# First low parts of x on GpSimd, absolute values and mixing copies on ScalarE, and four transfers issued later

## Chip, cores, metric

One Trainium2 chip; the program runs on all 8 cores, each on its own 16 of the 128 batch rows, with no exchange between cores. The metric is device time in microseconds (us) of the slowest core. Engine names in the rows: PE is TensorE (PEld its weight loads), DVE is VectorE, ACT is ScalarE, POOL is GpSimd, SP is SyncE, which here only issues DMAs.

## What is computed

```python
# x: (128 batch, 64 channels, 1024 steps) float32; four index vectors of 128
x = x + _L0_cond_ref(x, len, ...)      # causal long convolution per channel, masked by len[b], plus D*x
x = x + _L1_cond_ref(x, A1, B1, id1)   # low rank: (x B1[id]^T) A1[id]^T, rank 16, over the 1024 steps
x = x + _L2_cond_ref(x, A2, B2, id2)   # low rank again, 64 adapters
x = x + _L3_cond_ref(x, W, bias, id3)  # 64x64 channel mix with bias, chosen by id3
# the convolution's taps:
#   dtA = (-exp(log_A_real) + 1j*A_imag) * exp(log_dt);  Cs = (C0+1j*C1)*(exp(dtA)-1)/A
#   K[h, l] = 2 * Re( sum_n Cs[h,n] * exp(dtA[h,n]*l) )
```

## The kernel before

Each core has 16 batch rows (B), 64 channels (H) and 1024 steps (L). Values that need float32 accuracy go through TensorE as two float16 parts: a high part (a ScalarE copy that rounds) and a low part (a VectorE subtraction).

**Taps.** VectorE first works out the parameters of all channels (`parameters()`, some fifty small operations, each mostly waiting for the one before). Then the 64 channels are handled in four groups g = 0 to 3 of 8, 16, 20 and 20 channels. For a group, `turns(g)` on VectorE makes the phases in turns, reduced by rounding, with absolute values where a cosine is wanted (L591 for the whole `cu`, L595 for 64 rows of `tv`). `trig(g)` on ScalarE takes the sines, `decay(g)` the exponentials of `decay_arguments(g)`. `tables(g)` on VectorE multiplies them, `kernel_products(g)` on TensorE (L776, L780) makes the taps, `high_k` and `low_k` split them, and `store_k` writes them to DRAM (`k_rows`), from where SP loads each channel back as a Toeplitz tile `toep` (L304), eight slots ahead of use.

**Convolution.** 16 chunks n of 4 channels. TensorE runs `convolve(2n)`, `convolve(2n+1)` (L805) and `turn_x(n)` (L819). ScalarE copies the low product (`low_y`), VectorE adds and masks it in (`keep`, L656 and L659), ScalarE takes the high part of the new x (`high_x1`), VectorE the low one (`low_x1`, L663). `turn_x(n)` waits for `low_x1(n-1)`. The input itself is split by `high_x` (ScalarE, L377) and `low_x` (VectorE, L649), 8 channels at a time. Groups 2 and 3 of the taps are made between the chunks: `kernel_products(2)` stands behind `turn_x(0)` in TensorE's order, `kernel_products(3)` behind `turn_x(3)`; `turns(3)` follows `low_x1(1)` on VectorE.

**Adapters.** From chunk 4 on, TensorE also turns the gathered rows of B and A (`turn_b`, `turn_a`) and multiplies them (`join(k)`, chunks 6, 8, 10, 12). VectorE copies the result into the mixing matrix (`keep_mix(k)`, L690, eight small copies); the matrix's template comes from a 512 KB DMA of 2048 pieces. ScalarE's `high_b`, `high_at`, `high_a` and VectorE's `low_b`, `low_at`, `low_a` split the operands. `low_b(k)` stands in front of `low_x1(n)` on VectorE.

**Tail.** After chunk 15, for each of 8 pairs of batch rows, TensorE turns x back, applies both low-rank layers and the channel mix, and SP stores the rows.

Every engine runs its instructions in the order written. GpSimd's order is: a memset, the gathers of B for quads 0 and 1, eight gathers of W, the gathers of A for quads 0 and 1, a load of x, two memsets, then the later gathers and loads, and one subtraction (`iwl`, L357).

Of the kernel before, what the change touches and what calls it, by code (L numbers as in the profile page):

```python
# [17 lines left out]
H = 64  # L18
# [3 lines left out]
N = 64  # L22
# [171 lines left out]
def program(nc, x_back, par, d_skip, consts, ids, b_tab, a_tab, w_tab, out):  # L194
    V, S, PE, GP = nc.vector, nc.scalar, nc.tensor, nc.gpsimd
    with ExitStack() as ctx:
# [18 lines left out]
        decay_args, turns_u, turns_v = sem("decay_args"), sem("turns_u"), sem("turns_v")  # L215
# [66 lines left out]
        with nc.Block() as block:  # L282
            @block.sync
            def _(sp):
# [39 lines left out]
            def _(gp):  # L324
# [22 lines left out]
                gather_quad(a_tab, m.a_s, 0, a_gathered, None)  # L347
                gather_quad(a_tab, m.a_s, 1, a_gathered, None)
# [19 lines left out]
            def _(act):  # L368
# [53 lines left out]

                def low_y(n):
# [10 lines left out]
                high_x(0)  # L434
# [18 lines left out]
                for n in range(CHUNKS):  # L453
# [548 lines left out]
```

## Time and profile before

| | us |
|---|---|
| median of 3 runs (lowest to highest) | 204.95 (204.6 to 205.64) |
| the profiled execution | 204.56 |
| its slowest core's span (core 6) | 202.7 |
| spans of all cores | 194.0 to 202.7 |
| VectorE busy, core 6 | 141.0 (70%) |
| TensorE busy, core 6 | 131.9 (65%) |
| ScalarE busy, core 6 | 85.0 (42%) |

The span runs from a core's first to its last instruction; the 1.86 us beside it are outside. Busy time is a sum over the whole span and does not say which engine holds the others up: that is read from the order of events and from the waits, stage by stage.

### The profile page before, as it was taken

The page shows a single profiled execution, that of the slowest core. Times are in us where ns is not written, and L with a number is a line of the kernel's source. Part 1 is how long each engine was busy: PE and PEld are TensorE (multiplying, and loading weights), DVE is VectorE, ACT ScalarE, POOL GpSimd, SP SyncE. Part 2 cuts the span into 40 slices and gives each one's busy share as a digit, 9 for nine tenths or more (in the row PEclk, how much of TensorE's full clock was granted, in tenths as well). Part 3 has the DMA queues.
Part 4 walks back from the last instruction along what each step waited for, and adds up shares of the span by engine and source line. Part 5 has one row for each costly group of instructions (what it writes and reads, how often), then busy time and mean ns, then how long its engine had stood idle before and what let it go on. Part 6 is the DMA issues. An engine that isn't in the chain of part 4 may idle for free.

```text
span 202.7 us, 6692 instructions; the slowest of 8 cores (194.0 to 202.7 us)
## 1 busy us (share of the span) xinstructions
PE 131.9 (65%) x2960; PEld 110.1 (54%) x2960; DVE 141.0 (70%) x281; ACT 85.0 (42%) x120; POOL 22.5 (11%) x27
## 2 busy tenths in 40 slices
PE   0000101901945826979599895999999769999982
PEld 0000101801835725978499784999988756655730
DVE  3899887999518988267559796358777646775751
ACT  2236064074113771662651541534465224454441
POOL 1377710100100000011010112000000000000000
PEclk9999999995578995899889996589999979999999
DMA  4999858969999791689947974345700000243234
GB/s 86 247 313 289 232 162 200 231 187 229 231 244 234 209 223 28 147 193 204 225 127 230 243 208 117 81 123 148 178 3 6 3 0 3 103 177 138 107 126 184
DMA packets 13886, 32.55 MB, mean 161 GB/s; under 512 B 6242, under 2 KB 6434, under 8 KB 13858
## 3 DMA queue, kind: packets, MB, share of 16 engines
q1 hardware_dynamic: 9874, 25.85, 49.3%
q0 software_dynamic: 1840, 6.03, 9.9%
q10 hardware_dynamic: 2144, 0.25, 1.0%
q8 instruction: 23, 0.38, 0.8%
q14 instruction: 5, 0.04, 0.1%
HBM read 27.63 MB, written 4.49 MB: 158 GB/s over the span
## 4 chain that ended last, share of the span: by engine, by line
PE 50%; DVE 28%; issue 8%; ACT 6%; another core or an unknown queue 4%; DMA 1%; ACTq 1%; DVEq 0%
PE ps L805 21%; PE ps L839 5%; PE ps L885 4%; PE ps L819 3%; PE ps L831 3%; PE ps L940 3%; PE ps L934 2%; PE ps L948 2%; PE ps L854 2%; PE ps L897 2%; DVE ps L659 2%; DVE y L656 2%; DVE x L663 2%; PE ps L906 1%
## 5 line engine op out<-in xcount | busy, mean ns | idle before, releaser
L805 PE MATMUL ps<-xhl,toep 64*128 64x64 f16 (+11 forms) x2048 | 64.1, 221 | 12.7 <-issue 12.5
L805 PEld LDWEIGHTS ps<-xhl,toep 64*128 64x128 f16 x2048 | 59.0, 101 | 18.1 <-issue 15.2
L776 PE MATMUL ps<-k_v,k_u 128*32 128x32 f32 x128 | 2.6, 244 | 47.6 <-DVE k_v L611 47.6
L776 PEld LDWEIGHTS ps<-k_v,k_u 128*32 128x32 f32 x128 | 2.1, 153 | 48.2 <-DVE k_v L611 25.6
L432 ACT ACTIVATE x<-ps 128x512 f16<-128x512 f32 x16 | 9.6, 597 | 31.2 <-DVE ps L659 28.5
L428 ACT ACTIVATE y<-ps 128x512 f32<-128x512 f32 x16 | 9.5, 592 | 24.4 <-PE ps L805 24.4
L656 DVE TENSOR_TENSOR y<-ps,y 128x512 f32<-128x512 f32 x16 | 11.0, 688 | 12.5 <-ACT y L428 12.4
L679 DVE SCALAR_TENSOR_TENSOR a_hl<-work,a_hl 64x1024 f16<-64x1024 f32 x8 | 9.8, 1219 | 6.7 <-ACT a_hl L421 6.3
L663 DVE TENSOR_TENSOR x<-ps,x 128x512 f16<-128x512 f32 x16 | 11.0, 686 | 4.7 <-ACT x L432 4.6
L819 PE MATMUL ps<-xhl,reverse 128*64 128x256 f16 x128 | 11.5, 306 | 2.2 <-DVE x L663 2.2
L659 DVE COPY_PREDICATED ps<-mask,y 128x512 f32<-128x512 uint8 x16 | 11.2, 700 | 1.6
L483 ACT ACTIVATE toep<-ps 128x1024 f16<-128x1024 f32 x8 | 8.2, 1024 | 7.6 <-PE ps L885 7.6
L377 ACT ACTIVATE xhl<-x_back 128x1024 f16<-128x1024 f32 x8 | 8.4, 1048 | 6.2 <-DMA x_back<-in_x_back 6.2
L649 DVE TENSOR_TENSOR xhl<-x_back,xhl 128x1024 f16<-128x1024 f32 x8 | 10.9, 1361 | 0.0
L739 DVE CAST toep<-ps 128x1024 f16<-128x1024 f32 x8 | 9.8, 1225 | 1.4 <-PE ps L885 1.4
L326 POOL DMA_INDIRECT b_s<-in_b_tab,idx x4 | 4.3, 1064 | 49.1 <-PE ps L831 42.0
L839 PE MATMUL ps<-const,work 128*128 128x64 f32 x64 | 9.7, 313 | 0.0
L839 PEld LDWEIGHTS ps<-const,work 128*128 128x128 f32 x64 | 9.1, 226 | 1.0 <-issue 1.0
L419 ACT ACTIVATE a_hl<-work 64x1024 f16<-64x1024 f32 x8 | 8.4, 1056 | 2.8 <-issue 2.6
L885 PE MATMUL ps<-ident,x 128*128 128x128 f16 x128 | 9.3, 230 | 0.0
L496 ACT ACTIVATE toep<-ps,wn 128x512 f32<-128x512 f32 x8 | 5.5, 688 | 7.4 <-PE ps L942 7.4
L885 PEld LDWEIGHTS ps<-ident,x 128*128 128x128 f16 x128 | 8.5, 104 | 0.1
(122 smaller groups left out, 234.2 us busy)
## 6 DMA issues: line engine op xcount, KB each, us to landing
toep<-k_rows SPq DMA_DIRECT2D x64, 272.0 KB, 4.9
out<-toep SPq DMA_DIRECT2D x8, 512.0 KB, 2.7
x_back<-in_x_back SPq DMA_DIRECT2D x5, 512.0 KB, 8.2
x_back<-in_x_back POOLq DMA_DIRECT2D x3, 512.0 KB, 7.1
mix<-in_consts SPq DMA_DIRECT2D x1, 512.0 KB
const<-in_consts SPq DMA_DIRECT2D x1, 384.0 KB, 6.6
par_in<-in_par SPq DMA_DIRECT2D x1, 160.0 KB, 2.3
k_rows<-khl ACTq DMA_DIRECT2D x8, 20.0 KB, 7.7
```

What stands on the lines that cost most here:

```text
L428: S.activation(m.y[:, n % 2, :, :], conv_part(n, 1), ACT.Copy).then_inc(y_low, 1)
L432: S.activation(by_time(m.x1h, n), x_in_time, ACT.Copy).then_inc(x1h_ready, 1)
L649: V.tensor_tensor(m.xl[:, n % XHS, :, :], m.x_back[:, n % XBS, :, :], m.xh[:, n % XHS, :, :], ALU.subtract).then_inc(xl_ready, 1)
L656: V.tensor_tensor(m.y[:, n % 2, :, :], conv_part(n, 0), m.y[:, n % 2, :, :], ALU.add).then_inc(y_ready, 1)
L659: V.copy_predicated(x_in_time, m.mask[:].rearrange("p j b h -> p (j b) h"), m.y[:, n % 2, :, :]).then_inc(x1_ready, 1)
L663: V.tensor_tensor(by_time(m.x1l, n), x_in_time, by_time(m.x1h, n), ALU.subtract).then_inc(x1l_ready, 1)
L679: V.scalar_tensor_tensor(m.a_hl[0:HALF, p, :], m.a_s[own, p // 2 % 2, :], A_SCALE, m.a_hl[own, p, :], ALU.mult, ALU.subtract).then_inc(al_ ...
L739: V.tensor_copy(m.xn[:, p % 2, 1, :], turned(1)).then_inc(xn1_ready, 1)
L805: last = PE.matmul(to, m.toep[rows, q % TS, cols, part], xs, start=(d == 0 and part == 0), stop=(d == LAGS - 1 and part == 0))
L819: last = PE.matmul(x_turns[HALF * a:HALF * (a + 1), side], m.reverse[:, side, :], m.xhl[:, slot, part, first:first + 2, JB * a:JB * (a + 1 ...
L839: last = PE.matmul(turned_a[:, j, :, :], m.a_s[:, k % 2, j * P:(j + 1) * P], const(m, "ident_a").rearrange("p (b l r) -> p b l r", b=4, l= ...
L885: last = PE.matmul(turned(b)[:, j * P:(j + 1) * P], m.x1[:, j, 2 * p + b, :, :].rearrange("p s h -> p (s h)"), m.ident[:], start=True, sto ...
```

## The change

Four edits in one. (1) The two absolute values in `turns(g)` leave VectorE; `trig(g)` takes them on ScalarE with `Abs`, between its sines. (2) `low_x(0)` and `low_x(1)` leave VectorE; GpSimd makes them, as its first work after the memset, and ScalarE's `high_x(1)` moves up to right behind `high_x(0)`. (3) `keep_mix(k)` moves from VectorE to ScalarE, in front of `high_b` of the same chunk. (4) The template's DMA moves from SP to GpSimd's queue, where it waits for chunk 0 to be finished; the gathers of B and A for quad 1 and the x loads behind them wait for chunk 1. The zero pad of `k_rows` is issued earlier on SP.

```diff
             # SP
                 sp.dma_start(m.x_back[:, 0, :, :], ...)
+                sp.wait_ge(zeros_ready, 1)
+                sp.dma_start(m.k_rows[:, 0:P, :].rearrange("h z s -> h (z s)"), m.zeros[0:H, :]).then_inc(pad_stored, 16)
                 sp.dma_start(m.const[:, NFIRST:NCONST], ...)
...
-                sp.dma_start(m.mix[:].rearrange("k p c n -> k (p c) n"), consts[:, COL["mix"]]...).then_inc(mix_loaded, 16)
-                sp.wait_ge(zeros_ready, 1)
-                sp.dma_start(m.k_rows[:, 0:P, :] ...)
             # GpSimd
                 GP.memset(m.zeros[:], 0.0).then_inc(zeros_ready, 1)
+                for n in range(2):
+                    gp.wait_ge(xh_ready, n + 1)
+                    GP.tensor_tensor(m.xl[:, n, :, :], m.x_back[:, n, :, :], m.xh[:, n, :, :], ALU.subtract).then_inc(xl_ready, 1)
                 gp.wait_ge(idx_ready, 1)
                 gather_quad(b_tab, m.b_s, 0, b_gathered, None)
-                gather_quad(b_tab, m.b_s, 1, b_gathered, None)
...
                 gather_quad(a_tab, m.a_s, 0, a_gathered, None)
+                GP.memset(m.ath[:], 0.0).then_inc(at_cleared, 1)
+                GP.memset(m.atl[:], 0.0).then_inc(at_cleared, 1)
+                gp.wait_ge(x1l_ready, 1)
+                gp.dma_start(m.mix[:].rearrange("k p c n -> k (p c) n"), consts[:, COL["mix"]]...).then_inc(mix_loaded, 16)
+                gp.wait_ge(x1l_ready, 2)
+                gather_quad(b_tab, m.b_s, 1, b_gathered, None)
                 gather_quad(a_tab, m.a_s, 1, a_gathered, None)
                 load_x_back(5)
-                GP.memset(m.ath[:], 0.0).then_inc(at_cleared, 1)
-                GP.memset(m.atl[:], 0.0).then_inc(at_cleared, 1)
             # ScalarE
                 def trig(g):
-                    act.wait_ge(turns_u, 2 * g + 2)
-                    S.activation(su, tu, ACT.Sin, ...)
-                    S.activation(cu, cu, ACT.Sin, ...)
-                    act.wait_ge(turns_v, g + 1)
-                    S.activation(tv, tv, ACT.Sin, ...)
+                    act.wait_ge(turns_u, g + 1)
+                    S.activation(su, tu, ACT.Sin, scale=-TWO_PI).then_inc(trig_done, 1)
+                    S.activation(cu, tu, ACT.Abs).then_inc(folded, 1)
+                    act.wait_ge(turns_v, g + 1)
+                    S.activation(tv[0:N], tv[0:N], ACT.Abs).then_inc(folded, 1)
+                    act.wait_ge(folded, 2 * g + 1)
+                    S.activation(cu, cu, ACT.Sin, scale=-TWO_PI, bias=const(m, "half_pi")).then_inc(trig_done, 1)
+                    act.wait_ge(folded, 2 * g + 2)
+                    S.activation(tv, tv, ACT.Sin, scale=-TWO_PI, bias=const(m, "phase")).then_inc(trig_done, 1)
...
+                def keep_mix(k):
+                    if k == 0:
+                        act.wait_ge(mix_loaded, 16)
+                    act.wait_ge(g_done, k + 1)
+                    for b in range(4):
+                        p, own = 2 * k + b // 2, 2 * R * (b % 2)
+                        for row in (2 * own, 2 * own + 2 * R):
+                            S.activation(m.mix[row:row + R, p, :, own + R:own + 2 * R],
+                                         ps_g[2 * R * b:2 * R * b + R, R * b:R * (b + 1)].unsqueeze(1).broadcast_to([R, 2, R]),
+                                         ACT.Copy, scale=1 / A_SCALE).then_inc(mix_ready, 1)
...
                 high_x(0)
+                high_x(1)
                 act.wait_ge(consts_loaded, 16)
...
                 trig(1)
-                high_x(1)
                 high_k(1)
...
                     high_x1(n)
                     for k in range(QUADS):
+                        if n == JOIN[k]:
+                            keep_mix(k)
                         if n == TURN_B[k]:
                             high_b(k)
             # VectorE
                 def turns(g):
...
                     V.scalar_tensor_tensor(tu, rounded, MAGIC, tu, ALU.subtract, ALU.subtract).then_inc(turns_u, 1)
+                    dve.wait_ge(turns_u, g + 1)
                     step_of(V.tensor_tensor(tv, over_channels(m, 1, g), over_steps(m, "step_c", g), ALU.mult))
-                    dve.wait_ge(turns_u, 2 * g + 1)
-                    V.scalar_tensor_tensor(cu, tu, -1.0, tu, ALU.mult, ALU.max).then_inc(turns_u, 1)
                     settle()
                     link(V.tensor_scalar(rounded, tv, MAGIC, None, ALU.add))
-                    link(V.scalar_tensor_tensor(tv, rounded, MAGIC, tv, ALU.subtract, ALU.subtract))
-                    V.scalar_tensor_tensor(tv[0:N], tv[0:N], -1.0, tv[0:N], ALU.mult, ALU.max).then_inc(turns_v, 1)
+                    V.scalar_tensor_tensor(tv, rounded, MAGIC, tv, ALU.subtract, ALU.subtract).then_inc(turns_v, 1)
...
                 def low_x(n):
                     dve.wait_ge(xh_ready, n + 1)
+                    dve.wait_ge(xl_ready, 2)
...
-                low_x(0)
-                low_x(1)
...
-                        if n == JOIN[k]:
-                            keep_mix(k)
```

## Rows read from the trace of the kernel before

**Rows 1.** Cores: span and mean granted TensorE clock.
```profile
core 0: 200.7 us, clock 0.904
core 6: 202.7 us, clock 0.906
```
**Rows 2.** Timeline, VectorE, core 6, 9 to 50 us: start, duration, operation.
```profile
9.18 0.43 DVE L588 SCALAR_TENSOR_TENSOR k_tu<-k_rounded,k_tu 128x256 f32<-128x256 f32 x1
...
20.44 0.42 DVE L603 TENSOR_TENSOR k_su<-k_su,par 128x256 f32<-128x256 f32 x1
...
22.37 1.22 DVE L649 TENSOR_TENSOR xhl<-x_back,xhl 128x1024 f16<-128x1024 f32 x1
23.51 0.69 DVE L580 TENSOR_TENSOR k_eu<-par,const 128x512 f32<-128x512 f32 x1
...
26.24 0.23 DVE L615 TENSOR_TENSOR khl<-ps,khl 128x64 f16<-128x64 f32 x1 [1.45 <-ACT khl L397]
...
31.16 0.67 DVE L603 TENSOR_TENSOR k_su<-k_su,par 128x512 f32<-128x512 f32 x1
...
36.04 1.21 DVE L649 TENSOR_TENSOR xhl<-x_back,xhl 128x1024 f16<-128x1024 f32 x1
37.17 0.82 DVE L586 TENSOR_TENSOR k_tu<-par,const 128x640 f32<-128x640 f32 x1
...
42.89 0.81 DVE L580 TENSOR_TENSOR k_eu<-par,const 128x640 f32<-128x640 f32 x1
```
**Rows 3.** Timeline, ScalarE, core 6, 8 to 31 us: as above.
```profile
8.23 1.06 ACT L377 ACTIVATE xhl<-x_back 128x1024 f16<-128x1024 f32 x1 [6.20 <-DMA x_back<-in_x_back]
...
14.70 0.26 ACT L437 ACTIVATE work<-work 128x64 f32<-128x64 f32 x1
14.87 0.24 ACT L438 ACTIVATE work<-work 128x64 f32<-128x64 f32 x1
...
25.96 0.24 ACT L397 ACTIVATE khl<-ps 128x64 f16<-128x64 f32 x1 [7.32 <-remote]
...
28.57 1.28 ACT L381 ACT_TABLE_LOAD   x1
29.86 0.63 ACT L381 ACTIVATE k_su<-k_tu 128x512 f32<-128x512 f32 x1
30.40 0.71 ACT L382 ACTIVATE k_cu<-k_cu,const 128x512 f32<-128x512 f32 x1
```
**Rows 4.** Timeline, GpSimd, core 6.
```profile
120.77 2.11 POOL L357 TENSOR_TENSOR iwl<-iw,iwh 64x1024 f16<-64x1024 f32 x1 [8.49 <-ACT iwh L401]
```
**Rows 5.** Timeline, VectorE, core 6, while GpSimd subtracts.
```profile
121.58 2.38 DVE L649 TENSOR_TENSOR xhl<-x_back,xhl 128x1024 f16<-128x1024 f32 x1
```
**Rows 6.** Timeline, TensorE, core 6: the last wait for tables, a gap.
```profile
49.84 0.76 PE L776 MATMUL ps<-k_v,k_u 128*32 128x32 f32 x40 [9.28 <-DVE k_v L611]
...
58.45 0.82 PE L805 MATMUL ps<-xhl,toep 64*128 64x128 f16 x30 [2.77 <-issue]
```
**Rows 7.** Timeline, VectorE, core 6, chunk 2 begins.
```profile
62.78 0.81 DVE L586 TENSOR_TENSOR k_tu<-par,const 128x640 f32<-128x640 f32 x1
...
70.02 0.69 DVE L656 TENSOR_TENSOR y<-ps,y 128x512 f32<-128x512 f32 x1
```
**Rows 8.** Timeline, VectorE, core 0: chunk 6.
```profile
101.86 1.71 DVE L690 TENSOR_SCALAR mix<-ps 16x32 f32<-16x32 f32 x8
104.04 1.23 DVE L668 TENSOR_TENSOR bt<-ps,bt 128x1024 f16<-128x1024 f32 x1 [0.47 <-ACT bt L405]
```
**Rows 9.** Timeline, ScalarE, core 0: chunk 6.
```profile
101.98 0.60 ACT L432 ACTIVATE x<-ps 128x512 f16<-128x512 f32 x1 [0.69 <-DVE ps L659]
102.98 1.02 ACT L405 ACTIVATE bt<-ps 128x1024 f16<-128x1024 f32 x1 [0.40 <-PE ps L831]
```
**Rows 10.** Timeline, TensorE, core 0: `turn_x(8)`.
```profile
112.26 0.63 PE L819 MATMUL ps<-xhl,reverse 128*64 128x256 f16 x8 [0.26 <-DVE x L663]
```
**Rows 11.** Busy by stretch, core 6: engines, PE clock, DMA share, GB/s.
```profile
60.00:75.00 15.00, 9.28 (x276) 7.79 (x272) 13.31 (x19) 9.02 (x12) 0.00 (x0) 0.93 0.92 222
```

More of the change, by code:

```diff
@@ L214, in program @@
         d_ready, ident_ready, reverse_ready = sem("d_ready"), sem("ident_ready"), sem("reverse_ready")
-        decay_args, turns_u, turns_v = sem("decay_args"), sem("turns_u"), sem("turns_v")
+        decay_args, turns_u, turns_v, folded = (sem(n) for n in ("decay_args", "turns_u", "turns_v", "folded"))
         trig_done, decay_done, weighed, tables_ready = (sem(n) for n in ("trig_done", "decay_done", "weighed", "tables_ready"))
@@ L293, in _ @@
                     sp.dma_start(m.x_back[:, n, :, :], x_back[:, n * BANK_CH:(n + 1) * BANK_CH, :]).then_inc(first_x_back_loaded[n], 16)
-                sp.dma_start(m.mix[:].rearrange("k p c n -> k (p c) n"),
-                             consts[:, COL["mix"]].unsqueeze(1).broadcast_to([P, 2 * PAIRS, 4 * R])).then_inc(mix_loaded, 16)
-                sp.wait_ge(zeros_ready, 1)
-                sp.dma_start(m.k_rows[:, 0:P, :].rearrange("h z s -> h (z s)"), m.zeros[0:H, :]).then_inc(pad_stored, 16)
                 def load_toeplitz(q):
@@ L347, in _ @@
                 gather_quad(a_tab, m.a_s, 0, a_gathered, None)
+                GP.memset(m.ath[:], 0.0).then_inc(at_cleared, 1)
+                GP.memset(m.atl[:], 0.0).then_inc(at_cleared, 1)
+                gp.wait_ge(x1l_ready, 1)
+                gp.dma_start(m.mix[:].rearrange("k p c n -> k (p c) n"),
+                             consts[:, COL["mix"]].unsqueeze(1).broadcast_to([P, 2 * PAIRS, 4 * R])).then_inc(mix_loaded, 16)
+                gp.wait_ge(x1l_ready, 2)
+                gather_quad(b_tab, m.b_s, 1, b_gathered, None)
                 gather_quad(a_tab, m.a_s, 1, a_gathered, None)
                 load_x_back(5)
-                GP.memset(m.ath[:], 0.0).then_inc(at_cleared, 1)
-                GP.memset(m.atl[:], 0.0).then_inc(at_cleared, 1)
                 for n in range(CHUNKS - 1):
@@ L379, in trig @@
                 def trig(g):
-                    act.wait_ge(turns_u, 2 * g + 2)
-                    S.activation(group(m.su, g), group(m.tu, g), ACT.Sin, scale=-TWO_PI).then_inc(trig_done, 1)
-                    S.activation(group(m.cu, g), group(m.cu, g), ACT.Sin, scale=-TWO_PI, bias=const(m, "half_pi")).then_inc(trig_done, 1)
+                    su, cu, tu, tv = (group(t, g) for t in (m.su, m.cu, m.tu, m.tv))
+                    act.wait_ge(turns_u, g + 1)
+                    S.activation(su, tu, ACT.Sin, scale=-TWO_PI).then_inc(trig_done, 1)
+                    S.activation(cu, tu, ACT.Abs).then_inc(folded, 1)
                     act.wait_ge(turns_v, g + 1)
-                    S.activation(group(m.tv, g), group(m.tv, g), ACT.Sin, scale=-TWO_PI, bias=const(m, "phase")).then_inc(trig_done, 1)
+                    S.activation(tv[0:N], tv[0:N], ACT.Abs).then_inc(folded, 1)
[3 more added lines that the diff above has]
+                    S.activation(tv, tv, ACT.Sin, scale=-TWO_PI, bias=const(m, "phase")).then_inc(trig_done, 1)
                 def decay(g):
@@ L583, in turns @@
                 def turns(g):
-                    tu, tv, rounded, cu = (group(t, g) for t in (m.tu, m.tv, m.rounded, m.cu))
+                    tu, tv, rounded = (group(t, g) for t in (m.tu, m.tv, m.rounded))
                     link(V.tensor_tensor(tu, over_channels(m, 1, g), over_steps(m, "step_a", g), ALU.mult))
@@ L680, in low_a @@
                                            ALU.mult, ALU.subtract).then_inc(al_ready, 1)
-                def keep_mix(k):
-                    if k == 0:
-                        dve.wait_ge(mix_loaded, 16)
-                    dve.wait_ge(g_done, k + 1)
-                    for b in range(4):
-                        p, own = 2 * k + b // 2, 2 * R * (b % 2)
-                        for row in (2 * own, 2 * own + 2 * R):
-                            V.tensor_scalar(m.mix[row:row + R, p, :, own + R:own + 2 * R],
-                                            ps_g[2 * R * b:2 * R * b + R, R * b:R * (b + 1)].unsqueeze(1).broadcast_to([R, 2, R]),
-                                            1 / A_SCALE, None, ALU.mult).then_inc(mix_ready, 1)
                 parameters()
```

## The prediction, written before the changed kernel was run

> **What bounds the kernel now.** I read the spans of the cores first. Core 6 sets the time with 202.7 us; core 0 follows with 200.7 [rows 1]. Then I read the order of events on each engine. Up to 50 us VectorE is the chain: it makes the parameters and the tables of three groups almost without a pause, and TensorE, which has `kernel_products(2)` in front of chunk 1, stands still for 9.28 us until 49.84 because of it [rows 6]. So what VectorE saves or loses before 49.84 moves all the rest. In chunks 1 to 5 the chain goes through TensorE, ScalarE and VectorE in turn. From chunk 6 on TensorE is mostly the bound, but at some places it waits for `low_x1`, as core 0 does in front of `turn_x(8)` [rows 10]. Two things are not work: ScalarE starts its first tap copy in core 6 at 25.96, with 7.32 us of idle put down to an unknown queue [rows 3], and TensorE halts in mid-chunk for 2.77 us with nothing to wait for [rows 6]. I take both for instructions that arrive late.
>
> **Edit 2, the low parts of x on GpSimd.** On VectorE each costs its issue time: 23.51 - 22.37 = 1.14 for the first, 37.17 - 36.04 = 1.13 for the second [rows 2]. What GpSimd needs for one is not in the trace. The nearest row is `iwl`, the same subtraction with the same types on half the partitions: 2.11 us [rows 4]. If all lanes run side by side it stays 2.11; if time goes with the elements it is 4.22. A row of half the lanes on a lane-parallel engine points to the lower end, and I take 2.11.
>
> The cost is not on GpSimd but beside it. While `iwl` ran from 120.77 to 122.88, VectorE's subtraction L649, issued at 121.58, took 2.38 us and not 1.21, and ended 1.08 after GpSimd did [rows 4, 5, 2]. It stood until GpSimd was done. A VectorE operation with two inputs in SBUF therefore loses GpSimd's whole length less the 0.13 that it makes up: 1.98 us. `xh(0)` is there at 8.23 + 1.06 = 9.29 [rows 3], when VectorE is in `turns(0)` (L588 at 9.18 [rows 2]); nearly everything from there to 20.44 has two inputs in SBUF. The second follows when x 1 has landed, a few us later and still inside the parameters. So VectorE loses 2 x 1.98 = 3.96 us in its most critical stretch to save 2.27 later. The bounds are 0 (small operations slip through) and 7.9 to 8.2 (4.22 each).
>
> The Trainium skill (SBUF — State Buffer, Who interferes with whom) says that a GpSimd instruction that reads SBUF and a VectorE one with two SBUF inputs take one read interface as a lock, for the whole instruction. By it the loss would be 2 x 2.11 = 4.2 us, not 3.96; the row above agrees with it to 0.13 us each. It speaks against this edit.
>
> **Edit 1, absolute values on ScalarE.** They are not worth their length on VectorE, as they fill the time in which the next operation waits for the last. For 256 elements I count: L591 goes, but L589 can no longer overlap L588 and L593 no longer hides behind L591, so 0.34 becomes 0.09; L595 gives 0.34 to 0.47 back; together 0.56. For the 640 elements of group 2 the same count makes `turns(2)` 5.72 - 1.35 = 4.37 (5.72 is 42.89 - 37.17 [rows 2]). In group 2 ScalarE's longer chain hides under the decay arguments and the mask.
>
> In group 1 it doesn't. `tables(1)` comes straight behind `turns(1)`. From VectorE's L615 (26.24) ScalarE takes 3.62 to its first sine at 29.86, and issues one every 0.54 [rows 2, 3]. New: sine at 3.62, `Abs` at 4.16, `Abs` of `tv` at 4.70, cosine at 5.24, done at 5.24 + 0.71 = 5.95, so L603 at 5.99 instead of 31.16 - 26.24 = 4.92 [rows 2]: 1.07 later. In group 0 the parameters hide it. In group 3 the time from `turns(3)` to `keep(2)` is 70.02 - 62.78 = 7.24 [rows 7]; VectorE would need 1.35 less, but `low_y(2)` stands behind `trig(3)` on ScalarE, and counted the same way comes out at 7.2. Gain: 0 to 0.1; I take 0.
>
> No row shows an `Abs`. Its length is bounded by the sines of the same size (0.63) and the order above. If it wanted a table of its own, each group would pay two more loads of 1.28 [rows 3]. The Trainium skill (ScalarE: Activation LUTs, Table sets) says that abs is in every set; by that no load is added. No row here shows it.
>
> **Edit 3, `keep_mix` on ScalarE.** On VectorE the eight copies take 1.71 [rows 8]. On ScalarE two 64-element operations follow each other 0.17 apart, 0.24 for the last [rows 3]; eight make 7 x 0.15 or 0.17 + 0.24 = 1.3 to 1.4. Before, they ran on VectorE beside `high_b` on ScalarE. Now `high_b` stands behind them. In core 0 `high_x1(6)` is issued at 101.98, the copies could start at 102.5 and end at 103.75, and `high_b` starts there, not at 102.98: 0.77 later; `low_b` and `low_x1(6)` follow on VectorE, which was only 0.47 from them [rows 8, 9]. `turn_x(8)` has no slack [rows 10], so the most of it arrives. Chunk 10 repeats it with about 0.4 of slack less; in chunks 8 and 12 TensorE's halts or ScalarE's `high_a` decide. Bounds over all: 0.4 (only one arrives, as in core 6, where chunk 6 has the slack) to 1.4 (two and a piece). I take 0.9.
>
> **Edit 4, transfers.** None of what moves is needed soon: quad 1's rows in chunk 5, x 5 in chunk 6, the template in chunk 6, about 90 to 100 us; issued at 52 to 68 they land in time. The pad was not waited for. What they free is the queue before 30 us: 2 MB less. That may lift the hold in front of L397 in core 6; but with VectorE 3.4 us later the hold is covered anyway. What they collide with: between 60 and 75 us the DMA engines are 0.92 busy with 222 GB/s [rows 11], and 2.5 MB come on top (two gathers, three loads of x, in one go). The Toeplitz loads run eight slots ahead and can bear it. GpSimd's two memsets now fall into `turns(1)`; a covering wait of up to 0.9 there lies beside ScalarE's longer chain. I cost this edit at 0, with 2.77 (one more halt [rows 6]) as the other end.
>
> **The sum, core 6.** VectorE reaches `tables(0)` at 20.44 - 0.56 + 3.96 = 23.84. Its issue takes 1.93 (22.37 - 20.44), then, without `low_x(0)`, the decay arguments 1.21, so L615 starts at 26.98 and not 26.24: +0.74. Group 1: +1.07. `low_x(1)` gone: -1.13. `turns(2)`: -1.35. TensorE so leaves its wait at 49.84 - 0.67 = 49.2. Group 3: 0. `keep_mix`: +0.9. Total +0.23: 204.56 becomes 204.8 in terms of the profiled execution, which lies 0.39 under the median of 204.95, so the median becomes 205.2. Core 0 had no hold at 25.96, so it loses more in front, but starts 2 us lower.
>
> **The rivals.**
> (a) The likeliest, 0.40: as summed, 205.2, own range 204.3 to 206.9.
> (b) VectorE's small operations slip past GpSimd's. For: the one row that shows the standstill is a long operation. Against: that the same L649 is struck in every core. With the hold at 25.96 gone too the time is 205.2 - 3.96 = 201.2; with the hold staying, 204.4. 0.15.
> (c) The front is freed and core 6 loses its handicap; core 0 then sets the time: 200.7 + 0.2 + 0.9 = 201.8, plus 1.86 and 0.39, about 204.0, and down to 203 if it has luck with its halts. 0.15.
> (d) The burst at 60 to 68 us, in the stretch where ScalarE and VectorE hand over to each other, delays instructions on one of them: 2.77 on top, 208.0. It decides from one such hold on the chain on. For: DMA 0.92 busy. Against: the load before it falls. 0.22.
> (e) A GpSimd subtraction takes 4.22: 205.2 + 2 x 2.11 = 209.4. 0.06.
> (f) `Abs` costs table loads: two in group 1 and two in group 3, 205.2 + 4 x 1.28 = 210.3. 0.02.
>
> **How the numbers follow.** A measurement of this kernel tells about 0.5% from no change: 203.9 to 206.0 is the same. Faster: most of (b) and (c), 0.26. Slower: (d), (e), (f) and the upper end of (a), 0.38. Same: 0.36. The range of 201.8 to 208.6 leaves out the low half of (b) and (e) and (f), under 0.2.
>
> **What would show it.** Two GpSimd subtractions of 2.1 us between 9 and 16 us, and beside each one VectorE operation of over 2 us where its kind takes 0.4; L603 of group 0 near 23.8; 6.0 us from L615 to L603 in group 1; `kernel_products(2)` near 49.2 in all cores alike; no added table loads; `high_b` 0.8 later in chunk 6 and TensorE waiting for `low_x1` in front of `turn_x(7)`, `turn_x(8)` or `turn_x(11)`. I am wrong if VectorE passes 9 to 16 us undisturbed, or if the halts of TensorE and the others' late instructions change by more than 1 us in sum.

## The result, and the profile after the change

The changed kernel took 215.59 us in the median of 4 runs (211.56 to 217.9), the kernel before on the same chip 205.29 us (204.6 to 206.13). The ratio is 1.038, 95% interval 1.021 to 1.055: slower. (In some executions of any of these kernels the cores of a die take longer at a lower granted clock; the ratios leave such executions out and the medians don't, and both the profiled execution of the changed kernel, 217.9 us, and all six of run 15 are among them, so 3.8% of 205.29 is 7.9 us and not 10.3.) The forecast was 205.2 us, range 201.8 to 208.6.

The spans of the profiled execution, as in [rows 1]:

```profile
core 0: 208.2 us, clock 0.910
core 1: 215.8 us, clock 0.902
core 2: 204.6 us, clock 0.925
core 3: 213.5 us, clock 0.888
core 4: 206.6 us, clock 0.913
...
core 6: 205.8 us, clock 0.912
```

GpSimd and VectorE in core 6 (two timelines, start, duration, operation), where the forecast expected the standstill:

```profile
8.91 2.26 POOL L339 TENSOR_TENSOR xhl<-x_back,xhl 128x1024 f16<-128x1024 f32 x1 [7.86 <-ACT xhl L382]
13.11 2.24 POOL L339 TENSOR_TENSOR xhl<-x_back,xhl 128x1024 f16<-128x1024 f32 x1 [1.94 <-ACT xhl L382]
15.52 1.07 POOL L324 DMA_INDIRECT b_s<-in_b_tab,idx  x1 [0.17 <-issue]
...
26.95 0.94 POOL L324 DMA_INDIRECT work<-in_a_tab,idx  x1 [0.30 <-issue]
27.90 0.96 POOL L348 MEMSET ath<- 128x1024 f16 x1
28.79 0.96 POOL L349 MEMSET atl<- 128x1024 f16 x1
```
```profile
9.23 2.22 DVE L612 SCALAR_TENSOR_TENSOR k_tu<-k_rounded,k_tu 128x256 f32<-128x256 f32 x1
...
13.29 2.11 DVE L569 TENSOR_SCALAR work<-par 128x64 f32<-128x64 f32 x1
...
23.70 0.42 DVE L625 TENSOR_TENSOR k_su<-k_su,par 128x256 f32<-128x256 f32 x1
...
26.96 0.22 DVE L637 TENSOR_TENSOR khl<-ps,khl 128x64 f16<-128x64 f32 x1
...
27.81 2.23 DVE L611 TENSOR_SCALAR k_rounded<-k_tu 128x512 f32<-128x512 f32 x1
...
33.98 0.69 DVE L625 TENSOR_TENSOR k_su<-k_su,par 128x512 f32<-128x512 f32 x1 [1.31 <-ACT k_cu L392]
```

Both subtractions hold one VectorE instruction each, as forecast, and group 0's tables start at 23.70 [rows 2]. What was not forecast stands lower down: the two memsets hold L611 for 2.23 us, and the gathers, which began at 7.8 before, begin at 15.5.

In cores 0 to 3 more happens. TensorE's last recorded product of group 0 ends at 26.23 in core 0, but ScalarE's first tap copy, which waits for it, starts at 32.11 (timelines of TensorE and ScalarE, core 0; compare L397 in [rows 3] and the wait in [rows 6]):

```profile
25.95 0.28 PE L787 MATMUL ps<-d_in,const 1*32 1x2 f32 x8
...
54.55 0.76 PE L783 MATMUL ps<-k_v,k_u 128*32 128x32 f32 x40 [7.10 <-DVE k_v L633]
```
```profile
32.11 0.24 ACT L407 ACTIVATE khl<-ps 128x64 f16<-128x64 f32 x1 [10.05 <-remote]
```

The copy starts at 30.2 to 32.1 in cores 0 to 3 and at 26.0 to 26.6 in cores 4 to 7. No product is missing from the record: group 0 has 8 products and 4 for the lag column, recorded as 16 and 8 rows, as group 1 has 16 and 4 in 32 and 8 rows. So what is late lies between the end of TensorE's last product and the start of ScalarE's copy, and the profile doesn't show on which of the two engines. I call it the hold. Core 6 leaves the long wait at 50.21, core 0 at 54.55. TensorE's first row behind it, and its next halt, in core 6 [rows 6], and the stretch of [rows 11]:

```profile
50.21 0.76 PE L783 MATMUL ps<-k_v,k_u 128*32 128x32 f32 x40 [5.25 <-DVE k_v L633]
...
58.32 0.65 PE L812 MATMUL ps<-xhl,toep 64*128 64x128 f16 x30 [3.15 <-issue]
```
```profile
60.00:75.00 15.00, 8.46 (x231) 7.51 (x227) 11.97 (x17) 10.09 (x13) 4.12 (x5) 0.86 1.05 245
```

And chunk 6 in core 0, ScalarE and VectorE [rows 8, 9]: `high_b` starts 2.17 us behind `high_x1`, 1.00 before.

```profile
108.72 0.60 ACT L454 ACTIVATE x<-ps 128x512 f16<-128x512 f32 x1 [0.69 <-DVE ps L682]
109.21 1.65 ACT L441 ACTIVATE mix<-ps 16x32 f32<-16x32 f32 x8
110.89 1.02 ACT L415 ACTIVATE bt<-ps 128x1024 f16<-128x1024 f32 x1
```
```profile
111.95 1.23 DVE L691 TENSOR_TENSOR bt<-ps,bt 128x1024 f16<-128x1024 f32 x1 [3.26 <-ACT bt L415]
```

To see where the time comes in, I took the start of `keep(n)` (VectorE's first instruction of a chunk) from each trace and its mean over the eight cores. One execution each, so 1 us at the end is noise, and the row of the change is that of its longest execution.

| kernel | chunk 0 | chunk 5 | chunk 6 | chunk 7 | chunk 10 | chunk 12 | end |
|---|---|---|---|---|---|---|---|
| before | 49.6 | 93.5 | 100.5 | 108.5 | 131.1 | 143.1 | 198.1 |
| after | 51.6 | 98.9 | 107.4 | 116.4 | 138.6 | 152.8 | 209.0 |
| edit 1 alone | 48.4 | 92.1 | 100.0 | 107.9 | 131.3 | 143.6 | 199.7 |
| edit 2 alone | 53.8 | 97.9 | 105.9 | 113.9 | 137.8 | 149.8 | 205.3 |
| edit 3 alone | 49.4 | 93.4 | 100.4 | 109.5 | 132.7 | 146.7 | 203.4 |
| edit 4 alone | 48.6 | 94.0 | 101.4 | 109.2 | 132.4 | 144.4 | 200.5 |
| change without edit 2 | 47.9 | 92.4 | 100.1 | 109.1 | 131.8 | 145.4 | 202.1 |

### The profile page after: what moved, and what is told of

Same layout as the page of the kernel before. It is cut to its first block, busy times and chain, and to the rows that moved or that the text cites. A ratio compares the mean times of both kernels' runs of the same rounds, so it can differ in the third digit from the quotient of the medians.

```text
span 215.8 us, 6698 instructions; the slowest of 8 cores (204.6 to 215.8 us)
## 1 busy us (share of the span) xinstructions
PE 132.9 (62%) x2960; PEld 110.9 (51%) x2960; DVE 132.4 (61%) x239; ACT 95.0 (44%) x160; POOL 28.1 (13%) x30
## 4 chain that ended last, share of the span: by engine, by line
PE 34%; DVE 29%; ACT 16%; issue 13%; another core or an unknown queue 4%; DMA 1%; ACTq 0%; DVEq 0%
PE ps L812 13%; PE ps L892 3%; DVE ps L682 3%; DVE y L679 3%; PE ps L846 3%; PE ps L947 2%; ACT mix L441 2%; DVE x L686 2%; PE ps L941 2%; PE ps L955 2%; ACT x L454 2%; ACT y L450 2%; PE ps L904 2%; DVE k_rounded L616 1%
## 5 line engine op out<-in xcount | busy, mean ns | idle before, releaser
L812 PE MATMUL ps<-xhl,toep 64*128 64x64 f16 (+11 forms) x2048 | 67.0, 227 | 20.4 <-issue 20.3
L812 PEld LDWEIGHTS ps<-xhl,toep 64*128 64x128 f16 x2048 | 61.8, 104 | 21.6 <-issue 18.4
L691 DVE TENSOR_TENSOR bt<-ps,bt 128x1024 f16<-128x1024 f32 x4 | 4.9, 1225 | 11.4 <-ACT bt L415 11.4
L826 PEld LDWEIGHTS ps<-xhl,reverse 128*64 128x64 f16 x128 | 6.3, 118 | 10.2 <-DVE x L686 5.0
L846 PE MATMUL ps<-const,work 128*128 128x64 f32 x64 | 10.2, 325 | 0.0
L846 PEld LDWEIGHTS ps<-const,work 128*128 128x128 f32 x64 | 9.6, 237 | 1.0 <-issue 1.0
L672 DVE TENSOR_TENSOR xhl<-x_back,xhl 128x1024 f16<-128x1024 f32 x6 | 8.5, 1424 | 0.0
```

The costliest lines, as they stand in the source:

```text
L672: V.tensor_tensor(m.xl[:, n % XHS, :, :], m.x_back[:, n % XBS, :, :], m.xh[:, n % XHS, :, :], ALU.subtract).then_inc(xl_ready, 1)
L812: last = PE.matmul(to, m.toep[rows, q % TS, cols, part], xs, start=(d == 0 and part == 0), stop=(d == LAGS - 1 and part == 0))
L826: last = PE.matmul(x_turns[HALF * a:HALF * (a + 1), side], m.reverse[:, side, :], m.xhl[:, slot, part, first:first + 2, JB * a:JB * (a + 1 ...
L846: last = PE.matmul(turned_a[:, j, :, :], m.a_s[:, k % 2, j * P:(j + 1) * P], const(m, "ident_a").rearrange("p (b l r) -> p b l r", b=4, l= ...
```

## The experiments

All on top of the kernel before, if nothing else is said, with the kernel before timed beside them on the same chip (medians 204.96 to 206.59 us on three chips). Ratios have a 95% interval behind them; where only two medians stand, there is none.

**1. Edit 1 alone.**
```
+ S.activation(cu, tu, ACT.Abs); S.activation(tv[0:N], tv[0:N], ACT.Abs)
- V.scalar_tensor_tensor(cu, tu, -1.0, tu, ...); V.scalar_tensor_tensor(tv[0:N], ...)
```


> Only the absolute values move, from VectorE to ScalarE; everything else is the kernel before. The profile after showed Abs at 0.40 to 0.72 us a piece and no added table loads. Theory A (the transfers moved into 60 to 100 us and the copies on ScalarE carry the loss): the front changes by a fraction of a microsecond, VectorE is relieved of about 0.5 us a group and ScalarE gets 1.1 us in the chain of group 1; 204.8 to 206.3 us. Theory B (ScalarE's longer program of the front is what holds its first tap copy until 30 to 32 us in cores 0 to 3): that copy moves from where it stood before to 30 us or later and the time is 207 us or more.

205.28 us, ratio 0.999 (0.994 to 1.003). Free, as Theory A had it: the 1.07 that ScalarE's chain costs in group 1 and the 1.35 that `turns(2)` gives back were costed to cancel. Theory B fell: the copy starts at 22.9 to 25.6 in all cores. Core 6 in group 1 (ScalarE) has one table load ahead of the first sine and none between sine and absolute value:
```profile
26.75 1.28 ACT L382 ACT_TABLE_LOAD   x1
28.05 0.63 ACT L382 ACTIVATE k_su<-k_tu 128x512 f32<-128x512 f32 x1
28.58 0.61 ACT L383 ACTIVATE k_cu<-k_tu 128x512 f32<-128x512 f32 x1
...
30.07 0.70 ACT L387 ACTIVATE k_cu<-k_cu,const 128x512 f32<-128x512 f32 x1
```

**2. Edit 2 alone.**
```
+ for n in range(2): gp.wait_ge(xh_ready, n + 1); GP.tensor_tensor(m.xl[:, n], ...)   # ahead of the gathers
+ high_x(1) behind high_x(0)
- low_x(0), low_x(1)
```


> Only the first two subtractions of low x move to GpSimd, with the second high x moved ahead on ScalarE. Theory A (lock of the pair VectorE and GpSimd): two VectorE instructions of the first turns last over 2 us beside the two subtractions, some 4 us later tables of group 0, of which the removed 2.3 us on VectorE come back ahead of chunk 0; TensorE leaves its long wait 0 to 2 us later, 205.5 to 207.5 us. Rival: the lock is hidden, since ScalarE or the arrival of data sets the tables; 204 to 205.3 us. If this edit carries the whole loss, it gives 209 us or more.

210.17 us, ratio 1.025 (1.017 to 1.033): above the range of either theory, more than half of the whole loss, and more than the 1.7 us that the lock was to cost (3.96 - 2.27). The copy in cores 0 to 3 is held here too, without any other edit (ScalarE, core 0; the last recorded product ends at 26.88):
```profile
31.61 0.24 ACT L400 ACTIVATE khl<-ps 128x64 f16<-128x64 f32 x1 [9.35 <-remote]
```

**3. Edit 3 alone.**
```
- VectorE: if n == JOIN[k]: keep_mix(k)
+ ScalarE: if n == JOIN[k]: keep_mix(k)      # ahead of high_b
```


> Only the eight copies of each keep_mix move to ScalarE, ahead of high_b there. They lasted 1.66 us in the profile after, with VectorE's low_b waiting behind them. Theory C (they delay the turns: three times 1.2 to 1.5 us, from the steps of the chunks 6, 10 and 12 in the profile after): about 4 us, 208 to 210.5 us. As the prediction priced it (0.4 to 1.4, taken at 0.9): 205.7 to 206.7 us. Rival: the steps of those chunks came from the transfers, and this edit alone gives 204.8 to 205.7 us.

208.02 us, ratio 1.016 (1.008 to 1.024): the low end of Theory C. The table shows it in the steps of chunk 6 (9.1 us, 8.0 before) and chunk 10 (7.6, 6.3), with 0.7 more in the step from chunk 11 to 12 (6.4, 5.7). These three stand out of all the runs that leave the copies on VectorE, which have 7.7 to 8.6, 6.1 to 6.5 and 5.7 to 5.8 there. The step of chunk 12, 7.0 instead of 5.9, does not: run 1 has 6.9 there with the copies on VectorE, and no `high_b` stands in chunk 12.

**4. Edit 4 alone.**
```
- SP: mix template, padding last; GpSimd: b and a gather of quad 1, load_x_back(5) ahead of the memsets
+ SP: padding fourth
+ GpSimd: wait x1l_ready 1: template; wait x1l_ready 2: both gathers, load_x_back(5)
```


> Only the DMA issues move: the padding up to the fourth place of SP's queue, the mixing template and the second quad's gathers on GpSimd behind chunks 0 and 1. Theory D (the burst at 60 to 100 us stretches TensorE's halts at fixed positions, in sum 12.5 us before and 20.3 us after, and lowers its clock there): 208 to 212 us, with the DMA busy share at 60 to 100 us near 1.0 and the halts behind the convolutions long as in the profile after. Rival: those halts came from the late front and its lower clock and not from the transfers; then this edit costs within 1 us, 204.5 to 206.3 us.

206.97 us, ratio 1.008 (1.001 to 1.014): between the two. The front is 1.0 us earlier, and the steps of chunks 3, 4 and 5 take 0.6, 1.0 and 0.4 us more.

**5. Gathers late, nothing else.** This parts edit 2 into the lock and what stands behind the subtractions on GpSimd.
```
+ high_x(1) behind high_x(0)
+ gp.wait_ge(sine_ready, 1)      # ahead of the first gather
```


> The kernel before, with the second high x moved ahead on ScalarE as in the change and GpSimd's gathers held until ScalarE's first sine (15.0 us before), which starts them within 1 us of where two subtractions put them; no subtraction moves, so no VectorE instruction is held beside one. Edit 2 alone cost 2.5% and its profile shows the first tap copy of cores 0 to 3 held to 31.6 to 33.4 us, 4.7 to 6.5 us behind TensorE's last recorded product, where the kernel before has at most 2.7 us. Theory L (the lock costs the time, the late gathers nothing): 204.8 to 206 us. Theory G (the gathers pushed 5 us later are what holds cores 0 to 3): the tap copies of one die held to 28 us or later, 207.5 to 209.5 us.

208.92 us, ratio 1.018 (1.009 to 1.027). Theory G by its time. Up to TensorE's first products no VectorE instruction is held, and TensorE starts at 22.56, yet in core 1 the copy starts at 29.70. GpSimd's last gathers and ScalarE's copy, core 1:
```profile
28.88 0.94 POOL L326 DMA_INDIRECT work<-in_a_tab,idx  x1 [0.27 <-issue]
30.09 0.94 POOL L326 DMA_INDIRECT work<-in_a_tab,idx  x1 [0.27 <-issue]
```
```profile
29.70 0.24 ACT L398 ACTIVATE khl<-ps 128x64 f16<-128x64 f32 x1 [11.09 <-remote]
```
Cores 0 to 3: 25.9, 29.7, 27.4, 29.9; cores 4 to 7: 23.3 to 23.4. So Theory G's 28 us is reached in two cores of the die, the hold is 2.5 to 6.7 us there, and with the gathers in their old place it is 1.0 to 2.2 us on the same die (run 1).

But the two memsets stand behind the gathers, and in cores 1 and 3 they now fall on group 1's turns (VectorE, core 1):
```profile
30.85 2.92 DVE L588 TENSOR_SCALAR k_rounded<-k_tu 128x512 f32<-128x512 f32 x1
```
In cores 0 and 2 the same instruction takes 0.43. Group 1's tables start 7.7 and 7.5 us behind the copy in cores 1 and 3, and 5.3 in the other two, so of the 7.0 us by which core 1's long wait ends later than before (56.09, 49.07) I estimate 2.4 at most for this lock and the rest for the hold. The run prices all that stands behind the subtractions, and not the hold alone.

**6. Subtractions behind the gathers.**
```
  gather_quad(a_tab, m.a_s, 1, a_gathered, None)
+ for n in range(2): GP.tensor_tensor(m.xl[:, n], ...)
  load_x_back(5)
```


> Edit 2 alone with another place: the two subtractions stand on GpSimd behind the last gather, ahead of its fourth load of x (some 23.9 us in the kernel before), so that the gathers keep their times and the tables of group 0 are free of the lock; the second high x stays ahead. Theory L: two VectorE instructions of the turns of group 1 last 2.1 us or more instead of 0.4 to 0.7, which is 3 to 4 us on the path, less 2.3 us of subtractions that VectorE no longer does: 206 to 207.5 us. Theory G (the late gathers were the price, a lock in group 1 is hidden behind the DMA loads of the Toeplitz tiles): 204.5 to 206 us. If the lock alone carries edit 2's whole loss: 209 us or more.

208.4 us, ratio 1.012 (1.004 to 1.019), Theory L by its ratio. The lock with the gathers in place (a load of x and the memsets still move, by some 4 us): the two subtractions run on end, and one VectorE instruction waits for both (GpSimd and VectorE, core 5; its twin at 27.93 takes 0.68):
```profile
23.25 4.20 POOL L351 TENSOR_TENSOR xhl<-x_back,xhl 128x1024 f16<-128x1024 f32 x2
```
```profile
22.69 5.31 DVE L583 TENSOR_TENSOR k_eu<-par,const 128x512 f32<-128x512 f32 x1
```
Runs 5 and 6 sum to 2.95%, run 2 has 2.49%. Their intervals overlap (0.9 to 2.7% and 0.4 to 1.9%), so which of the two parts is the larger is not shown.

**7. Mixing copies last in the chunk.**
```
  high_b(k); high_at(k); ... high_a(p)
+ if n == JOIN[k]: keep_mix(k)
```


> The copies of keep_mix on ScalarE as in the change, but last in the chunk's work instead of first: behind high_b and high_a. Theory C (the copies cost because high_b, and behind it VectorE's low_b, wait for the eight of them, 1.66 us at 0.21 us apart): high_b starts in the chunks 6, 8 and 10 as early as before (3.0 us behind chunk 6's start or less, 3.8 with the copies first) and most of the 1.6% goes: 204.5 to 206.2 us. Rival: ScalarE itself is the bound of those chunks and any 1.66 us more on it costs: 207.3 to 208.7 us.

205.23 us, ratio 1.001 (0.993 to 1.009): the whole 1.6% is gone. ScalarE, core 0, chunk 6; `high_b` is 0.99 behind `high_x1` again:
```profile
101.92 0.60 ACT L444 ACTIVATE x<-ps 128x512 f16<-128x512 f32 x1 [0.69 <-DVE ps L674]
102.91 1.02 ACT L405 ACTIVATE bt<-ps 128x1024 f16<-128x1024 f32 x1 [0.40 <-PE ps L832]
...
105.04 1.67 ACT L431 ACTIVATE mix<-ps 16x32 f32<-16x32 f32 x8
```

**8 and 9. Edit 4 with its gathers spaced.** First the b gather behind chunk 3 and the a gather behind chunk 4; then a behind chunk 2 and b behind chunk 4. `load_x_back(5)` behind chunk 0 in both.
```
+ if n == 2: gp.wait_ge(x1l_ready, 4); gather b       (second: n == 1, x1l_ready 3, gather a)
+ if n == 3: gp.wait_ge(x1l_ready, 5); gather a       (second: n == 3, x1l_ready 5, gather b)
```


> Edit 4 alone, but with the second quad's two gathers behind the chunks 3 and 4 instead of both behind chunk 1, and the fourth load of x behind chunk 0. With edit 4 alone the front came 1.0 us earlier in the mean over the cores (start of chunk 0 at 48.6 against 49.6 us) and the steps of the chunks 3 to 5 took 0.4 to 1.0 us more each. Theory D (it is the burst of the three transfers behind chunk 1 that costs): the steps of the chunks 1 to 4 fall back to those of before and the gain at the front stays: 203.5 to 205.3 us. Rival (whatever runs beside the convolutions costs the same wherever it stands): 206 to 207.5 us.

> Edit 4 alone with the second quad's a gather behind chunk 2, its b gather behind chunk 4 and the fourth load of x behind chunk 0. In the first spacing ScalarE's split of the a rows waited 2 us for the a gather in chunk 5, and VectorE 3 us behind it; here the gather has 15 us more. Theory D (what costs is the burst behind chunk 1): 203.8 to 205.5 us. Rival (a gather takes its toll of TensorE wherever it stands beside convolutions): 206 to 207.5 us, as edit 4 alone.

208.42 us, ratio 1.016 (1.009 to 1.024), and 208.34 us against 206.59. The first is a fault of mine: `high_a(2)` reads the a rows in chunk 5 and waited for the gather (core 1, 2.0 us). The second has no such wait and is still no better than the burst of run 4: its b gather meets two later ones at 90.5 to 97.8 us, and the step from chunk 5 to 6 is 9.4 us (7.0 before). Theory D fell.

**10 and 11. The eight output table gathers elsewhere.** Together behind chunk 0, and two by two behind the chunks 0 to 3.
```
- for p in range(PAIRS): gather(m.wn[:, p, :], ...)        # from the front
+ gp.wait_ge(x1l_ready, 1); the same eight                 (pairs: x1l_ready n + 1, two each)
```


> The kernel before with the eight gathers of the output tables behind chunk 0 instead of ahead of the second tables; all else in place, the last early gather stays near 22 us. So far the hold behind TensorE's first products (first tap copy against the last recorded product) ended 1.6 to 4.2 us behind the issue of the last early gather, in all four cores of one die. Theory G1 (the hold lasts until the last early gather is done): it stays as in the kernel before, to 25 to 26.7 us in one die. Theory G2 (it is the number of gathers beside the first products): it is gone, 0.1 us in all cores, and chunk 0 starts 0.7 to 1.2 us earlier in the mean. Time: 204 to 206.5 us, since the eight gathers then run beside the convolutions.

> The eight output table gathers two by two behind the chunks 0 to 3 instead of together behind chunk 0, where they took 206 to 208 us of time and TensorE, in the four cores of one die, started chunk 1 5 us later than in the other while it did a few matmuls at a time. Theory G (a train of gathers starves TensorE of its work while it lasts; a pair is short enough to hide): steps of the chunks 0 to 3 within 1 us of before in all cores, no hold at the first products, 204 to 205.5 us. Rival (each gather costs its share wherever it is): 206.5 to 208 us.

207.91 us against 205.32, and 207.81 against 206.59, both above the 204 to 206.5 us expected, the pairs in their rival's range. With the eight gone from the front the hold in front of the tap copy is at most 0.9 us in any core (2.7 before), though the last early gather keeps its time: G2. Behind chunk 0 the step from chunk 0 to 1 is 15.9 to 16.3 us in cores 4 to 7 and 9.9 to 11.9 in the others; in pairs it is 12.4 at most. This is run 10, 58 to 64 us, in core 4 and then in core 0, which issues the same gathers (busy PE, PEld, DVE, ACT, POOL with instruction counts, clock, DMA share, GB/s):
```profile
58.00:64.00 6.00, 3.58 (x50) 2.07 (x50) 0.00 (x0) 0.00 (x0) 4.90 (x6) 0.50 1.03 228
58.00:64.00 6.00, 4.97 (x120) 4.18 (x112) 4.10 (x6) 2.48 (x3) 4.93 (x6) 0.72 1.05 246
```
TensorE does 50 matmuls in core 4 and 120 in core 0.

**12. One gather moved.**
```
- gather_quad(a_tab, m.a_s, 1, ...) ahead of load_x_back(5)
+ gp.wait_ge(x1l_ready, 2); the same
```


> The kernel before with one gather moved alone: the second quad's first table (a) from 22.4 us to behind chunk 1; its x load stays in front. Theory G1: the last early gather is then at 21 us, the hold ends by 24.5 us, chunk 0 starts some 0.7 us earlier in the mean, and one gather beside the convolutions costs less than two and a load: 204 to 205.3 us. Rival (no hold goes, and the gather costs beside the convolutions): 205.3 to 206.5 us.

206.56 us against 205.32 (205.06 to 209.7 in 4 runs): the time tells nothing, and chunk 0 starts no earlier in the mean (49.5, 49.6 before). But the hold is gone (0.3 us at most in any core), as it is with two gathers fewer in runs 4, 8, 9 and 14 (0.1). Run 10 shows that a late last gather doesn't make the hold by itself; this run shows that taking the last one away is enough to lose it. Number and time both bear on it.

**13. Padding and template alone.**
```
- SP: mix template, padding last
+ SP: padding fourth; GpSimd: wait x1l_ready 1: template
```


> The other half of edit 4 alone: the padding up to fourth place and the mixing template behind chunk 0, all gathers in place. Theory D (the 0.75% of edit 4 come from the two gathers and the load of x behind chunk 1, not from these): 204.5 to 205.6 us. Rival (the template, 1920 packets fewer in the page of edit 4 alone, or the early padding carries it): 206 to 207.5 us.

205.26 us against 205.32, but ratio 1.009 (1.002 to 1.016): inconclusive. The interval covers all of edit 4's 0.75%, so whether that comes from the gathers or from the template and the padding is not shown.

**14. The change without edit 2.**


> The whole change without edit 2: absolute values and mixing copies on ScalarE, template and gathers moved, but low x on VectorE as before. If the losses add up as the single edits measured them (edit 2 2.5%, edit 3 1.6%, edit 4 0.75%, edit 1 none), this one stands 2.3% above before: 209 to 210.5 us. If edits 3 and 4 cost more together (the copies on ScalarE in chunks already slowed by transfers): 211 us or more. If edit 2 was the gate for the others, under 207 us.

208.13 us, 0.9 under what was expected, ratio 1.017 (1.006 to 1.029), and the sum of the single edits 1, 3 and 4 is 2.2%. Edit 2 is worth 2.1% inside the change and 2.5% alone: within their error, the losses add.

**15. The train of gathers doubled.** The second eight go to a buffer that nothing reads.
```
  gp.wait_ge(x1l_ready, 1); eight gathers to m.wn
+ eight gathers to m.wn2
```


> Sixteen gathers in one train behind chunk 0, the eight of the output tables and the same eight again into a buffer that nothing reads. Theory G: the step from chunk 0 to chunk 1, 15.9 us in the four cores of one die with eight (10.3 us in the other), grows by another 6 to 10 us in at least one die, as the train lasts 20 us instead of 10; 211 to 218 us. Rival (the hold is a property of that moment, not of the train): the step stays at 16 us or less and the time at 207 to 209.5 us.

221.66 us against 206.59 (218.75 to 224.26): Theory G, and more than it asked for. The step from chunk 0 to 1 is 18.8 to 27.8 us in cores 4 to 7 and 10.4 to 11.0 in cores 0 to 3. GpSimd's train and TensorE in core 5, then 60 to 75 us in core 5 and core 1 (busy PE, PEld, DVE, ACT, POOL with instruction counts, clock, DMA share, GB/s):
```profile
51.91 1.74 POOL L327 DMA_INDIRECT wn<-in_w_tab,idx  x1 [25.58 <-DVE x L668]
...
70.90 0.94 POOL L327 DMA_INDIRECT wn<-in_w_tab,idx  x1 [0.27 <-issue]
```
```profile
66.42 0.27 PE L810 MATMUL ps<-xhl,toep 64*128 64x96 f16 x2 [1.85 <-issue]
69.32 0.32 PE L810 MATMUL ps<-xhl,toep 64*128 64x192 f16 x1 [2.63 <-issue]
...
75.87 3.81 PE L810 MATMUL ps<-xhl,toep 64*128 64x192 f16 x106 [1.22 <-issue]
```
```profile
60.00:75.00 15.00, 3.35 (x22) 1.16 (x16) 0.00 (x0) 0.00 (x0) 10.58 (x12) 0.50 0.41 93
```
```profile
60.00:75.00 15.00, 9.45 (x266) 8.18 (x262) 13.39 (x19) 9.33 (x12) 12.54 (x12) 0.84 1.04 215
```
Both cores issue the same gathers. In core 5 TensorE gets 22 matmuls done in 15 us, in core 1 266, and core 5's DMA engines are the emptier ones. So DMA bandwidth is not what it lacks, and nothing that the profile shows is what it waits for. TensorE goes on 4 us behind the last gather's issue. In those 15 us core 5's DMA queues have one instruction load of 0.02 MB and core 1's have four, so a late instruction stream is not ruled out. The Trainium skill (SBUF — State Buffer, Who interferes with whom) says that PE and ACT never wait on anyone; that is its rule for SBUF's ports, and these rows show TensorE all but standing beside GpSimd's gathers, by whatever way.

**16 to 18. What is worth keeping.** Edits 1, 3 (last in the chunk) and 4 (second spacing) together; edits 1 and 3 with all transfers in place; and the same with GpSimd's two memsets at 1 us:
```
  GP.memset(m.zeros[:], 0.0).then_inc(zeros_ready, 1)
+ GP.memset(m.ath[:], 0.0); GP.memset(m.atl[:], 0.0)
```


> Absolute values on ScalarE, mixing copies last in the chunk on ScalarE, no subtraction on GpSimd, transfers of edit 4 spaced as in the run beside it. Each part alone measured: -0.15%, +0.09%, and the transfers 0.75% with the burst. Without edit 2, the change started chunk 0 at 47.9 us in the mean over the cores against 49.6 before. If that gain stays: 203 to 204.8 us. If the gathers take it back beside the convolutions: 205 to 206.8 us.

> The same without the memsets' move: only absolute values and mixing copies (last in their chunk) on ScalarE. Sum of the single runs -0.15% and +0.09%: ratio 0.997 to 1.003. Against the run beside it, it prices the memsets.

> The two parts of the change that measured no loss, absolute values on ScalarE and the mixing copies on ScalarE last in their chunk, with all transfers in their old places, and GpSimd's two memsets of the A table buffers (0.97 us each, at 24.5 us in the kernel before, where they hold a VectorE instruction of the second turns) put at 1 us, ahead of VectorE's first instruction at 3.0 us. Theory (the front is the one place where VectorE's time is on the path): two VectorE instructions of 0.68 us leave the turns of group 1, the held one gives back 0.4 to 0.6 us, ScalarE's chain takes 1.1 us more: chunk 0 starts 0.5 to 1.5 us earlier, and 0 to 1 us of it reaches the end: ratio 0.992 to 1.000. Rival (no part of this is on the path, or TensorE gives it back in its halts): ratio 0.998 to 1.004. If moving the last VectorE work out makes ScalarE the bound: above 1.005.

209.56 us against 206.59, above both ranges; 204.89 against 206.0, ratio 0.995 (0.989 to 1.000); 205.36, ratio 0.995 (0.988 to 1.001). The second is half a per cent ahead of the kernel before, at the edge of what the measurement tells. The memsets' move takes the lock away (the same VectorE line 0.43 instead of 0.82 us, core 6), but no time:
```profile
26.08 0.43 DVE L607 TENSOR_SCALAR k_rounded<-k_tu 128x512 f32<-128x512 f32 x1
```
```profile
26.05 0.82 DVE L607 TENSOR_SCALAR k_rounded<-k_tu 128x512 f32<-128x512 f32 x1
```

## Why the prediction was wrong

Slower had a chance of 0.38, and the time came out 7 us above the range's upper end (215.59, 208.6). The prediction's own sign of being wrong is there too: in core 6 TensorE's halts in the convolutions without a visible cause sum to 15.7 us, 12.5 before. By its own steps:

- **Front of core 6.** Group 0's tables 23.70 (forecast 23.84), the tap subtraction 26.96 (26.98), both right. From group 1's tables to the end of the long wait 50.21 - 33.98 = 16.23 us, 18.68 before: -2.45, forecast -2.48. Right. Between them group 1 took 33.98 - 26.96 = 7.02 instead of 5.99: I let the memsets' lock lie beside ScalarE's longer chain, and it held the turns at the chain's head. So 50.2 instead of 49.2.
- **"The cost is not on GpSimd but beside it."** This step failed. I priced what the subtractions do to VectorE and didn't name what is queued behind them on GpSimd: ten gathers (twelve with edit 2 alone), some 6 us later. Run 5 puts that at 1.8%, 3.6 us, of which part is the memsets' lock, and run 6 puts the subtractions' lock with its refund at 1.2%, 2.4 us. Forecast: nothing for the first, and 1.7 us (3.96 - 2.27) for the second.
- **"In all cores alike."** Failed: the long wait ends at 48.9 to 50.2 in cores 4 to 7 and at 52.8 to 54.6 in cores 0 to 3. Of the 7.32 us of idle ahead of L397 [rows 3], which I called late instructions and "covered anyway", 2.71 lie behind the end of TensorE's last product. This hold goes with the gathers beside it, on the four cores of one die, and it wasn't covered: pushed later, the gathers made it up to 5.9 us long in the change and up to 6.7 in run 5, where runs 1, 3 and 7 have 2.2 at most.
- **`keep_mix`, +0.9.** Mis-sized: 1.6% (0.8 to 2.4), 3.2 us, above my bound of 1.4. The copies start 0.21 us apart and last 1.65 together, I had 1.3 to 1.4; and the delay, 1.17 in core 0's chunk 6 where I had 0.77, arrives whole in two steps (1.1 in chunk 6, 1.3 in chunk 10, which I had given 0.4 less), and the step from chunk 11 to 12, which I didn't have, is 0.7 longer. That chunks 8 and 12 would not carry it is borne out as far as the runs tell.
- **Edit 4, 0.** Mis-sized: 0.75% (0.1 to 1.4), 1.5 us, with longer steps of chunks 3 to 5. Rival (d) had the stretch nearly right (its burst does lie there: DMA share 1.02 between 60 and 75 us in core 6 of run 4, 0.92 before), but that the burst is what costs is not shown, as runs 9 and 13 tell. Its 208.0 was too low for what happened in all.
- **Edit 1 and the rivals.** Edit 1 is free as costed. (a) fell with its range and (c) with it, as core 1 set the time. (b), (e) and (f) fell: both locks struck, a subtraction takes 2.24 and not 4.22, no table load was added. By the Trainium skill (ScalarE: Activation LUTs, Table sets) abs needs no load of its own; run 1 agrees.
- **The lock's reach.** That both subtractions struck was in part luck. I tied the lock to VectorE operations with two inputs in SBUF. L569 and L611 have one and were held 2.11 and 2.23 us, L611 by memsets that read nothing. Both are scalar operations of the kind that takes 0.43 us for 512 elements where a two-input one takes 0.69. The Trainium skill (SBUF — State Buffer, Who interferes with whom) names this case too: `tensor_scalar` can enter a mode with two ports, and in it VectorE contends with GpSimd. The rows agree, and I had used half of the rule.

Single edits sum to 4.7%, the change has 3.8% (2.1 to 5.5).

Left open: by what way the gathers delay the tap copy and TensorE, and why on one die only. Which die it is went with the chip and not with the kernel: the first in all six traces of one chip that show a hold (runs 1, 2, 3, 5, 6, 7), the second in those of the two other chips (runs 10, 13, 15, 17, 18, and weakly 11 and 12); the trace of the kernel before has it on the second and that of the change on the first, and on which chips those were taken isn't on record. In the front no instruction load shows in the DMA rows of the held cores while they are held (26 to 32 us, core 0 of the change and core 1 of run 5).

## What to carry to other kernels

An instruction put ahead of a queue delays what stands behind it, and that can cost as much as the instruction: list those first, and their transfers. Work moved to an engine with slack belongs behind the one instruction there that others wait for; the same eight copies cost 1.6% ahead of it and, as far as run 7 tells, nothing behind it. Keep long trains of GpSimd gathers away from TensorE's dense stretches, and GpSimd's elementwise work away from VectorE's critical ones.

## What the runs showed of the hardware that was not expected

- A train of 8 gathers (1.25 us apart) beside a convolution stretched one step from 10 to 16 us on the four cores of one die; 16 stretched it to 18.8 to 27.8. In cores 0 to 3, with the same trains, that step was 9.9 to 11.9 and 10.4 to 11.0.
- A GpSimd memset of 0.96 us with no input holds VectorE as well: 2.23 us for an operation of 0.43, with two of them on end.
- VectorE's standstill lasts as long as GpSimd's instructions follow each other: 5.31 us for a 0.69 us operation.
- ScalarE copies of 16x32 from PSUM start 0.21 us apart, where two 128x64 sines started 0.17 apart [rows 3].
